# Alternating the gate and hidden planes of the own tokens on TensorE, with four rotating banks for the hidden planes

## The edit

The own groups' planes are made in pairs, gate plane j and then hidden plane j. Hidden planes of groups 1 to 3 rotate over banks 2, 6, 7 and 3, gate planes over banks 4 and 5. The first part's output blocks move between pairs of group 2. The small product for the next layer's bias moves from bank 3, behind the second part's output blocks, to bank 1, behind the first pair of group 1. The orders of ScalarE and VectorE follow; the table load stays behind the last sigmoid.

```diff
@@ -247,11 +247,11 @@
             return GROUPS[grp] if grp == 0 else part_cols(grp - 1)
 
         def gate_bank(grp, j):
-            return (bank[4 + j % 2] if grp == 1 else bank[4 + j])[:, 0:GROUPS[grp].stop - GROUPS[grp].start]
+
+            return (bank[4 + j] if grp == 0 else bank[4 + j % 2])[:, 0:GROUPS[grp].stop - GROUPS[grp].start]
 
         def hidden_bank(grp, j):
-            return (bank[j] if grp == 0 else bank[6 + j % 2] if grp == 1 else bank[4 + j]
-                    )[:, 0:GROUPS[grp].stop - GROUPS[grp].start]
+            return (bank[j] if grp == 0 else bank[(2, 6, 7, 3)[j]])[:, 0:GROUPS[grp].stop - GROUPS[grp].start]
 
         def up_hi_made(p, j):
 
@@ -499,21 +499,23 @@
             act.wait_ge(s_wo_gated, 1)
             nc.scalar.activation(w_hi["wo"][:], wo_gated[:], ACT.Copy, scale=WSCALE).then_inc(s_w_hi["wo"], 1)
             gate_planes(0)
-            gate_planes(1)
+            gate_planes(1, range(2))
             mixed_high(0, 0)
+            gate_planes(1, (2,))
             mixed_high(0, 1)
+            gate_planes(1, (3,))
+            mixed_high(0, 2)
             gate_planes(2, (0,))
-            mixed_high(0, 2)
+            mixed_high(0, 3)
             gate_planes(2, range(1, 3))
-            mixed_high(0, 3)
+            mixed_high(1, 0)
             gate_planes(2, (3,))
-            for j in range(2):
-                mixed_high(1, j)
-            gate_planes(3, range(2))
+            mixed_high(1, 1)
+            gate_planes(3, (0,))
             mixed_high(1, 2)
-            gate_planes(3, (2,))
+            gate_planes(3, (1,))
             mixed_high(1, 3)
-            gate_planes(3, (3,))
+            gate_planes(3, range(2, 4))
             load_table(ACT.Gelu)
             for j in range(2):
                 mixed_high(2, j)
@@ -606,8 +608,7 @@
 
                 at = gate_cols(grp)
                 dve.wait_ge(s_h_psum, J * grp + j + 1)
-                if grp <= 1:
-                    dve.wait_ge(s_z, J * grp + j + 1)
+                dve.wait_ge(s_z, J * grp + j + 1)
                 if grp == 1:
                     dve.wait_ge(s_scan, j + 1)
                 nc.vector.scalar_tensor_tensor(out=bb[:, j, at], in0=hidden_bank(grp, j), scalar=bh64[:, j:j + 1],
@@ -617,8 +618,7 @@
 
                 at = gate_cols(grp)
                 dve.wait_ge(s_b, J * grp + j + 1)
-                if grp <= 1:
-                    dve.wait_ge(s_a, J * grp + j + 1)
+                dve.wait_ge(s_a, J * grp + j + 1)
                 first = GROUPS[grp].start
                 if grp == 0:
                     state = 0.0
@@ -722,7 +722,7 @@
             def next_bias_column():
 
                 dve.wait_ge(s_next_bias_psum, 1)
-                nc.vector.tensor_scalar(next_bias[:], bank[3][:, 0:POSTS], cols[:, C_NB:C_NB + 1], None, ALU.add
+                nc.vector.tensor_scalar(next_bias[:], bank[1][:, 0:POSTS], cols[:, C_NB:C_NB + 1], None, ALU.add
                                         ).then_inc(s_next_bias, 1)
 
             def mixed_low(p, j):
@@ -821,57 +821,50 @@
                                     ).then_inc(s_carry, 1)
             for j in range(J):
                 driven(1, j)
-                if j in (1, 2):
-                    summed(0, j - 1)
-                if j < J - 1:
-                    scanned(1, j)
+                scanned(1, j)
+                summed(0, j)
+            next_bias_column()
             dve.wait_ge(s_rows, 2)
             dve.wait_ge(s_xg, PT)
-            summed(0, 2)
-            scanned(1, 3)
-            summed(0, 3)
-            driven(2, 0)
-            scanned(2, 0)
-            driven(2, 1)
-            summed(1, 0)
-            scanned(2, 1)
-            summed(1, 1)
+            for j in range(2):
+                driven(2, j)
+                scanned(2, j)
+                summed(1, j)
+            driven(2, 2)
+            scanned(2, 2)
             residual1(0)
             stats2(0)
-            driven(2, 2)
+            driven(2, 3)
             moments2(0)
-            driven(2, 3)
-            scanned(2, 2)
+            scanned(2, 3)
             variance2(0)
             centred2(0)
             summed(1, 2)
-            scanned(2, 3)
+            summed(1, 3)
             modulated2(0)
-            summed(1, 3)
+            driven(3, 0)
             stats3(0)
+            scanned(3, 0)
             mixed_low(1, 1)
             moments3(0)
-            driven(3, 0)
+            driven(3, 1)
             variance3(0)
-            scanned(3, 0)
-            driven(3, 1)
+            scanned(3, 1)
             summed(2, 0)
-            scanned(3, 1)
             driven(3, 2)
             summed(2, 1)
+            scanned(3, 2)
             driven(3, 3)
-            for j in range(2, 4):
-                scanned(3, j)
+            summed(2, 2)
+            scanned(3, 3)
             residual1(1)
-            for j in range(2, 4):
-                summed(2, j)
+            summed(2, 3)
             stats2(1)
             turned2_low(0)
             moments2(1)
             mixed_low(2, 2)
             variance2(1)
             centred2(1)
-            next_bias_column()
             attended(0)
             stats2(2)
             modulated2(1)
@@ -995,39 +988,36 @@
                     mm.then_inc(s_h_psum, 1)
 
             def gate_plane(grp, j):
-                if grp == 1:
-                    pe.wait_ge(s_a, J + j - 1)
-                    if j == 0:
-                        pe.wait_ge(s_xin_lo1, J)
-                elif grp == 2:
-                    if j < 2:
-                        pe.wait_ge(s_a, 2 * J)
-                    else:
-                        pe.wait_ge(s_b, J + j + 1)
-                else:
-                    pe.wait_ge(s_b, J * (grp - 1) + j + 1)
+                pe.wait_ge(s_a, J * grp + j - 1)
+                if (grp, j) == (1, 0):
+                    pe.wait_ge(s_xin_lo1, J)
                 for i in range(J):
                     mm = product(gate_bank(grp, j), "wz", i, plane(j), xin_hi[:, i, GROUPS[grp]], xin_lo[:, i, GROUPS[grp]],
                                  i == 0, i == J - 1)
                 mm.then_inc(s_z_psum, 1)
 
             def hidden_plane(grp, j):
-                if grp == 1 and j < 2:
+                if grp == 1:
                     pe.wait_ge(s_a, J)
-                elif grp == 1:
-                    pe.wait_ge(s_b, J + j - 1)
+                    pe.wait_ge(s_b, J - 1 if j < J - 1 else J)
                 else:
-                    pe.wait_ge(s_a, J * grp + j + 1)
+                    pe.wait_ge(s_b, J * (grp - 1) + j + 1)
                 for i in range(J):
                     mm = product(hidden_bank(grp, j), "wh", i, plane(j), xin_hi[:, i, GROUPS[grp]],
                                  xin_lo[:, i, GROUPS[grp]], i == 0, i == J - 1)
                 mm.then_inc(s_h_psum, 1)
+
+            def gates_of(grp, j):
+                gate_plane(grp, j)
+                hidden_plane(grp, j)
 
             def output_block(p, j):
                 if j == 0:
                     if p == 0:
                         pe.wait_ge(s_w_lo["wo"], 1)
                         pe.wait_ge(s_b, J)
+                    elif p == 1:
+                        pe.wait_ge(s_next_bias, 1)
                 pe.wait_ge(s_s_hi[j], p + 1)
                 psum = [out_bank[p][:, tile_cols(i - PARTS[p].start)] for i in PARTS[p]]
                 at = [tile_cols(i) for i in PARTS[p]]
@@ -1135,9 +1125,9 @@
 
             def next_bias_product():
 
-                pe.wait_ge(s_w_lo["wo"], 1)
-                pe.wait_ge(s_b, J)
-                nc.tensor.matmul(bank[3][:, 0:POSTS], raw["wn"][:, 0], cols[:, C_EB2:C_EB2 + POSTS], start=True, stop=True
+                pe.wait_ge(s_raw["wn"][0], 16)
+                pe.wait_ge(s_b, J - 1)
+                nc.tensor.matmul(bank[1][:, 0:POSTS], raw["wn"][:, 0], cols[:, C_EB2:C_EB2 + POSTS], start=True, stop=True
                                  ).then_inc(s_next_bias_psum, 1)
 
             def modulation():
@@ -1179,26 +1169,23 @@
             skip_planes()
             gate_front()
             hidden_front()
+            gates_of(1, 0)
+            next_bias_product()
+            for j in range(1, J):
+                gates_of(1, j)
+            for j in range(2):
+                gates_of(2, j)
+            for j in range(2):
+                output_block(0, j)
+            gates_of(2, 2)
+            for j in range(2, 4):
+                output_block(0, j)
+            gates_of(2, 3)
             for j in range(J):
-                gate_plane(1, j)
-            for j in range(J):
-                hidden_plane(1, j)
-            for j in range(J):
-                gate_plane(2, j)
-            for j in range(2):
-                hidden_plane(2, j)
-            for j in range(J):
-                output_block(0, j)
-            for j in range(2, 4):
-                hidden_plane(2, j)
-            for j in range(J):
-                gate_plane(3, j)
```

(4 more changed lines are left out.)

## The program it belongs to

```python
h  = layernorm(x) * (1 + ca) + sa
x_in, x_skip = silu(h @ W1 + b1), silu(h @ W2 + b2)      # 128 -> 512 channels
z  = sigmoid(x_in @ Wz + bz)                             # gate,   512 -> 512
ht = x_in @ Wh + bh                                      # hidden, 512 -> 512
a, b = 1 - z, z * ht
h_t = a_t * h_{t-1} + b_t                                # scan along the tokens
x  = x + ga * ((x_skip + h_t) @ Wo + bo)
# then: layer norm, modulation (h2), layer norm @ attn_w + h2, per-expert gelu(. @ w1) @ w2,
# gelu(. @ next_w + next_b), x = x + gb * that
```

## The kernel as it stood

| | before |
|---|---|
| time, median of 2 | 87.38 us (87.14 to 87.62) |
| time of the profiled execution | 86.89 us |
| its span on the slowest core | 85.3 us (cores 84.0 to 85.3) |
| TensorE busy | 75.9 us, 89% |
| VectorE busy | 67.9 us, 80% |
| ScalarE busy | 46.0 us, 54% |
| GpSimd busy | 32.8 us, 38% |
| TensorE in 62 to 66, 66 to 70, 70 to 74, 74 to 78 us | busy 4.00, 2.76, 3.29, 4.00 us of 4 |
| granted clock in the same stretches | 1.00, 1.00, 0.75, 0.82 |

### Its profile

How to read it: one execution, slowest core, us unless ns; L and a number is a source line. 1 busy time by engine, 2 the same in 40 slices (tenths; PEclk the granted TensorE clock), 3 DMA queues, 4 the chain that set the end, 5 groups by cost and what they waited for, 6 DMA issues and landing times.

```text
span 85.3 us, 2151 instructions; the slowest of 8 cores (84.0 to 85.3 us)
## 1 busy us (share of the span) xinstructions
PE 75.9 (89%) x612; PEld 50.3 (59%) x612; DVE 67.9 (80%) x188; ACT 46.0 (54%) x107; POOL 32.8 (38%) x53
## 2 busy tenths in 40 slices
PE   1999988479999999999999999999999946999950
PEld 0353426324444454444468888999999833788820
DVE  2077862999999998999999329978899999779950
ACT  0602625657999921896005631384297624469840
POOL 4028175679119980000000000434257655456500
PEclk9999999999999999999999999999999998589999
DMA  0769999997200000000000000000000000000012
GB/s 3 209 171 193 251 306 353 297 301 255 77 4 0 0 0 0 0 0 0 0 8 0 0 0 0 4 8 4 0 8 0 0 0 4 0 0 8 4 61 61
DMA packets 3467, 5.52 MB, mean 65 GB/s; under 512 B 512, under 2 KB 1792, under 8 KB 3456
## 3 DMA queue, kind: packets, MB, share of 16 engines
q1 hardware_dynamic: 3024, 5.06, 20.4%
q10 hardware_dynamic: 432, 0.33, 1.3%
HBM read 5.13 MB, written 0.26 MB: 63 GB/s over the span
## 4 chain that ended last, share of the span: by engine, by line
PE 60%; DVE 15%; issue 10%; DMA 8%; SPq 1%; POOL 1%; ACT 1%; DVEq 0%; ACTq 0%
PE bank L919 15%; PE bank L923 15%; PE bank L920 14%; DMA x_all<-x 8%; PE bank L956 2%; PE bank L1104 2%; DVE xm_lo L597 2%; DVE hs L631 2%; DVE bb L613 2%; PE bank L1086 2%; DVE stats L559 2%; PE bank L1094 2%; PE bank L1087 2%; PE bank L1109 1%; POOL rstd L312 1%
## 5 line engine op out<-in xcount | busy, mean ns | idle before, releaser
L324 POOL TENSOR_TENSOR s_lo<-wh_raw,s_hi 128x128 f16<-128x128 f32 (+1 forms) x10 | 6.1, 607 | 27.7 <-ACT s_hi L447 27.7
L923 PE MATMUL bank<-xin_lo,wh_hi 128*128 128x128 f16 (+2 forms) x64 | 15.9, 272 | 0.0
L920 PE MATMUL bank<-xin_hi,wh_lo 128*128 128x128 f16 (+2 forms) x64 | 15.9, 272 | 0.0
L919 PE MATMUL bank<-xin_hi,wh_hi 128*128 128x128 f16 (+2 forms) x64 | 15.9, 272 | 0.0
L920 PE MATMUL bank<-xin_hi,wz_lo 128*128 128x128 f16 (+2 forms) x64 | 15.9, 272 | 0.0
L923 PE MATMUL bank<-xin_lo,wz_hi 128*128 128x128 f16 (+2 forms) x64 | 15.9, 272 | 0.0
L919 PE MATMUL bank<-xin_hi,wz_hi 128*128 128x128 f16 (+2 forms) x64 | 15.9, 272 | 0.0
L434 ACT ACTIVATE z<-bank,cols_sb 128x128 f32<-128x128 f32 (+2 forms) x16 | 7.6, 474 | 8.3 <-PE bank L923 8.1
L312 POOL TENSOR_TENSOR rstd<-var_eps,minus_half 128x2 f32<-128x2 f32 (+1 forms) x10 | 7.2, 722 | 9.8 <-DVE var_eps L570 9.8
L613 DVE SCALAR_TENSOR_TENSOR bb<-bank,bh,z 128x128 f32<-128x128 f32 (+2 forms) x16 | 7.4, 463 | 3.4 <-PE bank L923 3.4
L928 PE MATMUL bank<-zeros 128*128 128x512 f16 x15 | 6.9, 625 | 1.9 <-DVE zeros L771 1.9
(11 more groups left out here) (155 smaller groups left out, 176.2 us busy)
## 6 DMA issues: line engine op xcount, KB each, us to landing
wz_raw<-wz SPq DMA_DIRECT2D x2, 512.0 KB, 9.4
wh_raw<-wh SPq DMA_DIRECT2D x2, 512.0 KB, 12.2
w_raw<-w SPq DMA_DIRECT2D x2, 256.0 KB, 6.2
up_raw<-up SPq DMA_DIRECT2D x2, 256.0 KB, 11.5
dn_raw<-dn SPq DMA_DIRECT2D x2, 256.0 KB, 11.3
x_all<-x SPq DMA_DIRECT2D x1, 256.0 KB, 6.4
wmod_sb<-wmod SPq DMA_DIRECT2D x1, 256.0 KB, 6.9
wo_raw<-wo SPq DMA_DIRECT2D x1, 256.0 KB, 11.5
```

The costliest lines, as they stand in the source:

```text
L324: nc.gpsimd.tensor_tensor(s_lo[:, j, at], s32[:, j, at], s_hi[:, j, at], ALU.subtract).then_inc(s_s_lo[p][j], 1)
L919: nc.tensor.matmul(psum, w_hi[n][:, block, w_cols], v_hi, start=first, stop=False)
L920: nc.tensor.matmul(psum, w_lo[n][:, block, w_cols], v_hi, start=False, stop=False)
L923: return nc.tensor.matmul(psum, w_hi[n][:, block, w_cols], v_lo, start=False, stop=final)
```

## Forecast, written ahead of the run

The prediction took TensorE to set the pace around the change. Its terms, -1.0 for VectorE's backlog, +0.95 for the table load and +0.15 for GpSimd, summed to about +0.1 us; it forecast 87.5 us, range 86.6 to 88.3 us.

## Measured

New time over old: 1.0199, so slower.

The changed kernel takes 88.66 us (median of 11, 87.75 to 89.78) against 86.94 us for the kernel before (median of 10, 86.21 to 88.48). The ratio is 1.0199, with a 95% interval of 1.0152 to 1.0247, so the change makes the kernel 1.5 to 2.5% slower. The profiled execution took 88.8 us. In all that follows a time is the median of all executions, while ratios and intervals leave out executions in which one die's cores lagged at a lower clock or that lay over 1.5% above the fastest, so the two can differ a little.

A forecast was written before the change was run, and what follows sets the result against it.

The forecast's parts named there:

- TensorE's end near 66.4 us, and no bank wait: Own tokens' gate and hidden planes: TensorE runs them without a gap or bank stop, its last wh product staying near 66.4 us.
- The table load and the sigmoids later: ScalarE's end of own tokens: sigmoids end near 66.7 instead of 65.25, high half of h2T starts about 68.65; +0.95 us.
- GpSimd's +0.15 us: End of the own tokens: GpSimd gets s_hi of the last part later and gives back 0.1 to 0.3 us.
- "-1.0 for the backlog": VectorE ahead of the attention product: new order removes its 2.89 us wait for group 1 and its end backlog, about 1.0 us.
- The clock as the way to a slower kernel: TensorE idles longer between 67 and 70 us, granted clock falls earlier, expert products pay 1.5 us: 88.9 us; slower, chance 0.08.

## Afterwards

### Why the prediction was wrong

The prediction was 87.5 us, in a range of 86.6 to 88.3 us, with 84% for a time within 2% of before; 88.66 us lies above the range, and the ratio of 1.0199 at the very edge of the 2%. It was a sum of three terms: -1.0 us for VectorE's backlog, +0.95 us for the later table load of ScalarE, +0.15 us for GpSimd.

Some words for what follows. Group 1 is the first 256 own tokens, groups 2 and 3 the next 128 each. For each plane VectorE makes a product, a scan of it and a sum with the skip. The carry instruction is the one of VectorE that closes the 512 tokens before the own ones; times "after the carry" are medians over the eight cores. The tail is from VectorE's first attention result to its end.

**The main cause.** VectorE finishes the own tokens 0.94 us later (22.33 instead of 21.39 us after the carry). Its new order starts them 2.83 us earlier, but from the first product to the last sum it takes 22.09 instead of 18.32 us for the same planes. TensorE then comes to its dense expert products 1.03 us later, with 2.27 instead of 1.94 us of idle time since its last hidden product, and on six of eight cores its clock stays at the lower level for 6.8 instead of 3.4 us, which adds 0.74 us in the tail.

That VectorE's new order costs is shown by putting it alone into the kernel before: 90.59 us, with the last sum 2.93 us later. It isn't all of the 0.94 us: with VectorE's old order put back into the changed kernel (88.06 us) the last sum still comes 0.43 us later than before, beside the later table load. With GpSimd's reads beside group 1 cut in both kernels, the distance of their last sums falls from 0.87 to 0.41 us, counted from TensorE's last hidden product. The clock's part is shown by zero matmuls in TensorE's idle time: the changed kernel then took 86.76 us, with the last sum unmoved and the tail 1.86 us shorter, and with the same fill in the kernel before the two tails were 11.83 and 11.88 us, so that the 0.74 us were gone.

**TensorE's end near 66.4 us, and no bank wait: right.** The forecast was that TensorE would run all planes without a gap. The last hidden product stood at 66.56 us, and TensorE had no wait up to it.

**The table load and the sigmoids later: the times were right, the price was not.** The forecast put ScalarE's start on the high half of h2T (the input of the attention product) at 68.65 us, and it was at 68.65, but that did not cost 0.95 us. In the changed kernel VectorE came for the low half only at 70.35 us. With VectorE's old order put back (88.06 us), the later copies of ScalarE move two of GpSimd's low halves beside VectorE's two last sums, which take 0.90 instead of 0.48 us; the last sum and the low half come 0.34 us later against TensorE's last hidden product.

**GpSimd's +0.15 us.** No run separates this term. On core 2 TensorE's longest wait for GpSimd behind its last hidden product was 0.30 us, and 0.56 us before.

**"-1.0 for the backlog": the step that failed.** VectorE had waited 2.89 us for its first plane of group 1, and its last product stood 0.9 us behind its plane. The step assumed that filling the wait would take that backlog away, at the old price of each instruction. Neither held. The last product started at 68.64 instead of 67.32 us (0.97 us later against TensorE's last hidden product), so the term came out as a loss:
- The head start can't be kept. With VectorE's old order put back under TensorE's new one, VectorE also started 2.83 us earlier, then waited 2.28 us for planes of group 1 (0.49 us before) and 0.68 us for the first output blocks, and its last product started 19.70 us after the carry, as in the kernel before. So even there the term was zero. Idle time ahead of a queue that is fed by another engine isn't all to be had.
- In group 1 the new order used the head start up by being slower: the fourth product started only 0.26 us earlier. The four scans of the group took 1.23 us more together; 0.96 us of that went away when GpSimd's reads beside them were cut.
- From the first product of group 2 to the last sum VectorE took 1.7 us more. By kinds of instruction, the core medians give 0.72 us more idle time between instructions, 0.56 us for the sums, 0.22 us for the products, 0.14 us for the scans and 0.08 us for the moments. The old order put an independent instruction between a product and its scan, and the new one puts them side by side: the next instruction then starts 0.72 us after a product of 256 tokens, and not 0.38 us. The parts are counted in the trace; no run changed the neighbours alone.
- GpSimd's reads beside VectorE's scans make them 1.23 instead of 0.75 us. With GpSimd's first low halves cut to a column, the scans went back to 0.75 us, and the last sum came 0.85 us earlier in the changed kernel and 0.49 us in the one before. The prediction had no term for this. The Trainium skill, "SBUF — State Buffer", section "Who interferes with whom", says that a VectorE instruction with two SBUF inputs contends with a GpSimd instruction that reads SBUF, since the second input comes through the interface that both share. The scan reads a and bb, GpSimd reads the sum and its high half, and the trace agrees.

The Trainium skill, "VectorE: DVE Perf Modes", section "The DRAIN you can't avoid", reports eight copies in a row that took 13.88 us with a semaphore after each and the same with one behind the last alone, so that the semaphore cost nothing extra there. This pair differs, and its trace decides here: behind the same product, 0.72 us to a scan that waits for it and 0.38 us to an instruction that doesn't.

**The clock as the way to a slower kernel: the time was near by luck.** The prediction named it with 88.9 us: TensorE would idle longer, and its granted clock would fall earlier. It did not set in earlier: its start lay between 70.2 and 72.0 us before (on the seven cores that had it ahead of 80 us) and between 69.9 and 71.6 us after. It lasted twice as long on most cores. The prediction took 1.5 us for it and gave slower kernels 8%; it was 0.74 us, half of that, and came on top of VectorE's 0.94 us, which the prediction had as a gain.

What decides between 3.4 and 6.8 us isn't settled. The total of idle time doesn't: with VectorE's old order under TensorE's new one TensorE idled 1.91 us, as before, and four of eight cores still had 6.8 us at the lower clock. The distance from TensorE's last hidden product to its first expert product goes along with it over all executions, though that is no proof, and a few of the low means come from a lower clock early in the kernel:

| kernel | distance, us | cores with a mean clock under 0.97 |
|---|---|---|
| before, GpSimd's work cut | 5.57 | 1 of 80 |
| before | 5.88 | 14 of 208 |
| changed, GpSimd's work cut | 6.14 | 12 of 32 |
| changed, VectorE's old order | 6.28 | 14 of 32 |
| changed | 6.88 | 62 of 96 |
| before, VectorE's new order | 6.90 | 19 of 32 |

It isn't shown either what the old VectorE order with TensorE's new order would take at the full clock.

### What to carry to other kernels

Before filling an engine's idle time, look for the plane or tile that feeds it last: if that comes no earlier, the head start is gone by then (here all of 2.83 us). When an engine near saturation is reordered, price the neighbours: keep an independent instruction between producer and consumer, and see what the engine that shares its memory access does at that moment. And look at the spread of the clock over all cores, since the slowest core sets the time: here 1.9 us came back from a dozen matmuls of zeros, more than the change itself had moved.

### What the runs showed of the hardware

- The lower clock ahead of the expert products lasted 3.4 or 6.8 us on the cores of the kernel before and of the changed one that had it there. From 66 to 70 us, ahead of its fall at 72.0 and 71.6 us, TensorE had been busy 2.76 of 4 us on core 2 of the kernel before and 3.16 of 4 us on core 2 of the changed one.
- The tail takes 11.83 to 11.89 us with no lower clock, 12.7 to 13.04 us with 3.4 us of it in the kernel before and the changed one (up to 13.4 us with GpSimd's work cut in the kernel before), and 13.6 to 14.0 us with 6.8 us in the changed kernel. So the lower clock for 3.4 us costs about 0.8 to 1.2 us there, an estimate from these differences. That is less than half of its 3.4 us; from 70 to 74 us TensorE was busy only 2.58 of 4 us in the changed kernel.
- VectorE's two last sums (128x128) took 0.48 us together in the kernel before, and 0.90 us where two 128x128 instructions of GpSimd (0.86 us together) ran beside them.
- Two 128x256 low halves of GpSimd (0.67 us each) made the scans of VectorE beside them 1.23 instead of 0.75 us long; cut to one column, the scans were back at 0.75 us.
